# Splitting the second layer's up-weights at the layer boundary instead of through a copy in DRAM

### Which function is being tuned?

```python
x = x + L0_gnn(layernorm(x), adj)      # two batch norms
x = x + L0_ffn(layernorm(x))           # 8 experts, top 2, W1 [8,128,512], W2 [8,512,128]
x = x + L1_gnn(layernorm(x), adj)      # two graph products, then 4 LSTMs over windows of 1..4 tokens
x = x + L1_ffn(layernorm(x))           # 8 experts, top 2, again W1 and W2
# per expert:  h = gelu(x @ W1[e] + b1[e]);  out += w[:, e] * (h @ W2[e] + b2[e])
```

### What does the change do?

The 17 `v` steps become 8, one for each expert, and in the new order all stand between layer 0's last block and layer 1's first. Each loads the expert's float32 weights into one of two staging buffers and writes the halves straight into `W1h` and `W1l`. The DRAM copy and its semaphores are gone. `W2` and the bias `eb2` are loaded within step 1, thus before the load of expert 2. The place of most other steps in `ORDER` also changes; their number does not.

```diff
-ORDER = (... 841 marks; around layer 0's last block (the 170th x) and layer 1's first:
-   "...x..xz y........x .yyy.yx k x..."      (all 17 v earlier; blanks added here)
+ORDER = (... 836 marks; at the same place:
+   "...x.x .y..yvv..yvv..vv..vvy..xx ..."    (all 8 v)
...
-        W1_split = dram("W1_split", (2, P, E, H), F16)
...
-        wstage1 = area(H)
-        split1 = [area(H // 2).bitcast(F16) for _ in range(2)]
+        wstage1 = [area(H) for _ in range(2)]
...
 # SyncE
-            def split_weights(k):
-                e, use = divmod(k, 2)
-                if use:
-                    return
-                if e > 0:
-                    sp.wait_ge(weights_low, E + e)
-                    for low in range(2):
-                        sp.dma_start(W1_split[low][:, e - 1, :], split1[low]).then_inc(split_stored, 16)
-                if e < E:
-                    sp.dma_start(wstage1, fW1[1][e]).then_inc(expert1_loaded, 16)
-
-            def swap_weights():
-                sp.wait_ge(split_stored, 2 * 16 * E)
-                sp.wait_ge(up_done, 2 * NB0)
-                for low in range(2):
-                    sp.dma_start((W1l if low else W1h).rearrange("p e t c -> p (e t c)"),
-                                 W1_split[low].rearrange("p e h -> p (e h)")).then_inc(split_loaded, 16)
-                sp.wait_ge(down_done, NB0)
-                ... # W2, then eb2
+            def load_weights(e):
+                if e >= 2:
+                    sp.wait_ge(weights_low, E + e - 1)
+                sp.dma_start(wstage1[e % 2], fW1[1][e]).then_inc(swap_loaded[e % 2], 16)
+                if e == 1:
+                    sp.wait_ge(down_done, NB0)
+                    sp.dma_start(W2[:, :, :, :], fW2[1].rearrange("e (t p) d -> p e t d", p=P))\
+                      .then_inc(down_weights_loaded, 16)
+                    sp.wait_ge(result_ready, NB0)
+                    sp.dma_start(eb2[:, :, :], fb2[1].partition_broadcast(P)).then_inc(down_bias_loaded, 16)
...
 # TensorE, up(n)
                     if n == NB0:
-                        pe.wait_ge(split_loaded, 2 * 16)
+                        pe.wait_ge(weights_low, 2 * E)
...
 # ScalarE
-                    act.activation(split1[0], wstage1, ACT.Copy, scale=SC).then_inc(weights_high, 1)
+            def load_weights(e):
+                if e == 0:
+                    act.wait_ge(up_done, 2 * NB0)
+                high_half(1, e, wstage1[e % 2])     # waits for swap_loaded, writes W1h
...
 # VectorE
-                    stt(split1[1], wstage1, SC, split1[0], ALU.mult, ALU.subtract).then_inc(weights_low, 1)
+                    low_half(1, s[1], wstage1[s[1] % 2])   # waits for weights_high, writes W1l
```

More of the change, by code:

```diff
@@ L97, in leave @@
         self.base, self.k, self.i = self.base + self.per * count, 0, None
[L100 to L108, removed]
+ORDER = ("...................z............z........xxxxx..xzxzz...x..xxxx.z.xx..xxxxxxzx.x.xzxxx..xx....xx.y.."
+         "....y....x.x.x.xxx.xxxkxxx..x.xxx.xxxx.xxxkzxxxxxsxxx.x..x..xx.xxxx.xzx.x.xxzxxxxxxx.zxz.x.x.zzxxxx."
+         "xx.zxx.y...xyxx..x..xkx.xy.xkxyy.xy.sx.kxx.....x..xx..xxx....xx....x..xxx..xk..xxx..x..xxsx.xx..k..k"
+         ".x..xx..xx..xxxs.x.xxx....x..xxx..x..x..x..xxx.x.xx..x...x........x...x..x.x.xzxx..z.z...zxx..xxzz.x"
+         ".xx..x.x.y..yvv..yvv..vv..vvy..xx..xkxyyy..xxkxxxs.xkx....k.xx..x..xxx....xx....x..xxx..x..x..x..xxx"
+         ".xx...xxk..x..x.kxx...x.sxy.xx.xx.x.xz..zzs...x..xx..xzx..kx.x.xxx..x..xx..xxx..x.y...yx.xy.xx.x...."
+         "k.x..xx..xkx..x..xx..y..x..xxx..yx..x..x..xxx.xx...xx...x...x..x..x.x.xxzzxxs.xkxx....z.xxk..xx.zx.x"
+         "kx.y..x.xxxx..xyky..xx.xx.xxx..kxx..xx..xxy.x.xxx.x.xx..xx..xx...xxx.xxyxxxxkxxxkxzzxxxxxxyxxxxkxxxx"
+         "kyxxxxxxxxxxxxxyxykxkxxxxkyy.kkk")
 def main_steps():
@@ L144, in step_order @@
 def step_order():
-    def result_step(n):
-        return [("D", n)] + ([("SW",)] if n + 1 == NB0 else [])
     plan = []
@@ L155, in step_order @@
               "s": iter([("S", u) for u in range(UNITS)]),
-              "v": iter([("V", k) for k in range(2 * E + 1)])}
+              "v": iter([("V", e) for e in range(E)])}
     half, late = 0, None
@@ L162, in step_order @@
                 if late is not None:
-                    plan += result_step(late)
+                    plan.append(("D", late))
                     late = None
@@ L172, in step_order @@
             half += 1
-        if late is not None and mark in "ky":
-            plan += result_step(late)
+        if late is not None and mark in "kvy":
+            plan.append(("D", late))
             late = None
@@ L358, in graph_moe_kernel @@
         expert_loaded = sem("expert_loaded")
-        expert1_loaded = sem("expert1_loaded")
-        split_stored = sem("split_stored")
-        split_loaded = sem("split_loaded")
+        swap_loaded = [sem(f"swap_loaded{i}") for i in range(2)]
         down_weights_loaded = sem("down_weights_loaded")
@@ L604, in _ @@
                 elif s[0] == "V":
-                    split_weights(s[1])
-                elif s[0] == "SW":
-                    swap_weights()
+                    load_weights(s[1])
                 elif s[0] == "K" and s[1] >= NCH:
@@ L1038, in ln_root, with high_half @@
                 root(stat[:, 4, 0:ntiles], stat[:, 3, 0:ntiles], 1.0, 0.0)
[L1040 to L1044, removed]
+            def high_half(l, e, buf):
+                if l == 0:
+                    act.wait_ge(expert_loaded, 16 * (e + 1))
+                else:
+                    act.wait_ge(swap_loaded[e % 2], 16 * (e // 2 + 1))
+                scale = lng_s[:, bass.ds(e, 1)] if l == 0 else SC
+                act.activation(half_of_weights(e, 0), buf.rearrange("p (t c) -> p t c", t=HT), ACT.Copy, scale=scale)\
+                   .then_inc(weights_high, 1)
             def setup_and_graph0():
@@ L1087, in setup_and_graph0 @@
                     copy_hidden(2 * j + 1, 1)
-                    high_half(j, wstage)
+                    high_half(0, j, wstage)
                 copy_aggregate(NCH - 1, 1)
@@ L1091, in setup_and_graph0 @@
                 copy_hidden(NCH - 1, 1)
-                high_half(E - 1, wstage)
+                high_half(0, E - 1, wstage)
                 root(bnag[:, :, 1], bnag[:, :, 1], 1.0, 0.0)
@@ L1175, in gelu @@
                 last.then_inc(gelu_done, 1)
[L1177 to L1182, removed]
-                    act.activation(split1[0], wstage1, ACT.Copy, scale=SC).then_inc(weights_high, 1)
+            def load_weights(e):
+                if e == 0:
+                    act.wait_ge(up_done, 2 * NB0)
+                high_half(1, e, wstage1[e % 2])
             def normalise_unit(u):
@@ L1393, in pair @@
                     stats1(2 * j + 1)
-                    low_half(j, wstage)
+                    low_half(0, j, wstage)
                 normalise(0, 0)
@@ L1405, in graph0 @@
                 stats1(NCH - 1)
-                low_half(E - 1, wstage)
+                low_half(0, E - 1, wstage)
                 expert_bias()
@@ L1441, in graph0, with low_half @@
                 tt(bn2t[:, :], vec[:, R_BE2:R_BE2 + 1], bn2t[:, :], ALU.subtract).then_inc(norm2_ready, 1)
-            def low_half(e, buf):
-                dve.wait_ge(weights_high, e + 1)
-                stt(half_of_weights(e, 1), buf.rearrange("p (t c) -> p t c", t=HT), lng_s[:, bass.ds(e, 1)],
+            def low_half(l, e, buf):
+                dve.wait_ge(weights_high, E * l + e + 1)
+                scale = lng_s[:, bass.ds(e, 1)] if l == 0 else SC
+                stt(half_of_weights(e, 1), buf.rearrange("p (t c) -> p t c", t=HT), scale,
                     half_of_weights(e, 0), ALU.mult, ALU.subtract).then_inc(weights_low, 1)
[L1449 to L1452, removed]
-                    stt(split1[1], wstage1, SC, split1[0], ALU.mult, ALU.subtract).then_inc(weights_low, 1)
             def expert_bias():
@@ L1762, in _ @@
                 elif s[0] == "V":
-                    split_weights(s[1])
+                    low_half(1, s[1], wstage1[s[1] % 2])
                 elif s[0] == "K":
```

### Where does the old version spend its time?

How to read it: one execution, slowest core, us unless ns; L and a number is a source line. 1 busy time by engine, 2 the same in 40 slices (tenths; PEclk the granted TensorE clock), 3 DMA queues, 4 the chain that set the end, 5 groups by cost and what they waited for, 6 DMA issues and landing times.

```text
span 1246.1 us, 25709 instructions
## 1 busy us (share of the span) xinstructions
PE 1056.9 (85%) x7839; PEld 855.6 (69%) x7839; DVE 752.6 (60%) x2181; ACT 701.2 (56%) x1544; POOL 542.2 (44%) x600
## 2 busy tenths in 40 slices
PE   5988358968999898999888799888999979999890
PEld 4743247866887766768775577775876867898790
DVE  7857878636334855576855556686665785555132
ACT  3767255834566466566655466555756656655340
POOL 3036225765772750000077775037046327613764
PEclk9989569989999899999999899999999999999895
DMA  6159323444343421111235532112133423434552
GB/s 171 35 171 376 98 56 81 134 113 121 108 133 65 99 63 35 35 36 47 52 94 169 153 88 71 46 52 80 39 75 92 81 72 92 105 88 105 129 146 63
DMA packets 189036, 120.50 MB, mean 97 GB/s; under 512 B 110234, under 2 KB 170608, under 8 KB 188656
## 3 DMA queue, kind: packets, MB, share of 16 engines
q1 hardware_dynamic: 167792, 71.10, 22.7%
q0 software_dynamic: 21120, 47.81, 13.1%
HBM read 35.21 MB, written 60.42 MB: 77 GB/s over the span
## 4 chain that ended last, share of the span: by engine, by line
PE 55%; DVE 21%; POOL 9%; ACT 6%; issue 6%; DMA 3%; DVEq 0%; SPq 0%; ACTq 0%; POOLq 0%
PE ps L893 17%; POOL slots_in L686 6%; PE ps L877 4%; PE ps L878 4%; PE ps L879 4%; PE ps L960 3%; PE ps L789 3%; PE ps L962 3%; PE ps L961 3%; ACT hid L1223 2%; PE ps L754 2%; DVE x_tok L1637 2%; POOL arena L699 2%; PE ps L763 2%; PE ps L932 2%
## 5 line engine op out<-in xcount | busy, mean ns | idle before, releaser
L699 POOL DMA_INDIRECT arena<-slots_out,slot x256 | 249.4, 974 | 179.0 <-issue 121.0
L686 POOL DMA_INDIRECT slots_in<-hid,slot x208 | 206.3, 992 | 201.6 <-PE ps L879 101.5
L1223 ACT ACTIVATE hid<-ps,bsum 128x256 f32<-128x256 f32 (+2 forms) x312 | 154.7, 565 | 119.2 <-PE ps L972 87.0
L877 PE MATMUL ps<-hid,W1h 128*128 128x256 f16 x708 | 198.8, 281 | 18.8 <-DMA hid<-slots_in 17.5
L1172 ACT ACTIVATE arena<-ps,eb 128x256 f32<-128x256 f32 x356 | 143.2, 473 | 99.5 <-PE ps L879 98.3
L878 PE MATMUL ps<-hid,W1h 128*128 128x256 f16 x708 | 198.7, 281 | 0.0
L879 PE MATMUL ps<-hid,W1l 128*128 128x256 f16 x708 | 198.5, 280 | 0.0
L1172 ACT ACTIVATE hid<-ps,eb 128x256 f32<-128x256 f32 x352 | 141.3, 473 | 88.9 <-PE ps L879 87.7
L893 PE MATMUL ps<-W,arena 128*128 x1424 | 177.9, 279 | 6.1 <-DVE hid L1625 6.1
L893 PE MATMUL ps<-W,hid 128*128 x1408 | 174.1, 277 | 5.6 <-DVE hid L1625 5.0
L893 PEld LDWEIGHTS ps<-W,arena 128*128 128x128 f32 x1424 | 170.1, 196 | 8.7 <-issue 7.2
(11 more groups left out here) (251 smaller groups left out, 1872.8 us busy)
## 6 DMA issues: line engine op xcount, KB each, us to landing
slots_out<-hid SPq DMA_DIRECT2D x177, 128.0 KB
slots_in<-xl POOLq DMA_DIRECT2D x52, 256.0 KB, 10.6
arena<-in_L_ffn_W SPq DMA_DIRECT2D x16, 256.0 KB, 2.6
arena<-slots_out,slot POOLq DMA_INDIRECT x256
out<-x_tok SPq DMA_DIRECT2D x16, 256.0 KB
slots_in<-hid,slot POOLq DMA_INDIRECT x208
hid<-slots_in SPq DMA_TRANSPOSE x177
W_split<-arena SPq DMA_DIRECT2D x16, 128.0 KB
```

The lines of the kernel that those rows point to most:

```text
L686: pool.indirect_dma_start(slots_in[b], bass.IndirectOffsetOnAxis(ap=slot[:, l, k, t:t + 1], axis=0), lnh[t // 4][:, t % 4, :], None).then_ ...
L699: pool.indirect_dma_start(ygat[:, t % (4 * RINGC), k, :], None, slots_out[inst], bass.IndirectOffsetOnAxis(ap=slot[:, l, k, t:t + 1], axis ...
L877: mm(o, wh, b[:, 0:BLK], start=True, stop=False)
L1223: act.activation(gate[:, gt, 0:w], ps[:, gt, 0:w], ACT.Tanh, scale=(1.0 if gt == 2 else 0.5) / (SC * HSC), bias=bsum[:, (p - 1) * 4 + gt:( ...
```

### What were the times without the change?

| | |
|---|---|
| median of 3 | 1248.26 us (1247.27 to 1252.33) |
| profiled execution's own time | 1247.89 us |
| its span in the trace | 1246.1 us |
| TensorE matmul busy | 1056.9 us, 85% |
| VectorE busy | 752.6 us, 60% |
| ScalarE busy | 701.2 us, 56% |
| GpSimd busy | 542.2 us, 44% |
| DMA moved | 120.50 MB, 97 GB/s mean |
| chain that ended last, by engine | PE 55%, DVE 21%, POOL 9%, ACT 6%, issue 6%, DMA 3% |

### Faster or slower?

The kernel now needs 0.54% more time.

The changed kernel takes 1255.79 us (median of 5, 1254.24 to 1257.97) against 1248.45 us before (1247.27 to 1252.33): ratio 1.0054, 95% interval 1.0034 to 1.0073, so about 7 us slower.

The account below looks back on a forecast made before the run. At the layer boundary, where GpSimd leads the chain, TensorE was to wait 3 us for the load loop and 6 us behind splits, less 2 us given back: +7 us, so 1255 us, range 1243 to 1267.

Parts of the forecast that it names:

- the sum of +7 us: Whole kernel: about 3 us of TensorE waiting plus 6 us of delay from splits, less 2 us for work removed earlier.
- The old load has 11 us of slack: Layer boundary: the two 1 MB halves land at 683.6 us, the first layer-1 up-matmul starts at 694.5 us; no wait.
- removing the copy gives back 2 us: Before the boundary: sixteen 128 KB stores and the splits there go away beside a nearly full TensorE, giving 2 us.
- The load becomes a serial loop of 22 us: Boundary: four rounds of 4.05 us on two staging buffers, 16.2 us, plus about 6 us for down-weights queued ahead.
- TensorE waits about 3 us: Boundary: the load loop takes 22 us against the 19 us there now, so TensorE waits about 3 us.
- The splits and their waits for loads delay TensorE by half of the splits' 11.6 us of work, 6 us: Boundary: 8 splits on ScalarE and VectorE stand in program order between recurrent steps; about half delays TensorE, another 6 us.
- no row prices: Everything else: the new order can move the time some microseconds either way; no size was put in the sum.
- the way to the other side: Boundary: earlier scatters and four gathers relieve GpSimd, splits fall into idle time; about 1240 us; chance of faster 0.19.

### Why was the prediction right in its number, but not in its main step?

The forecast was 1255 us, slower, for 1255.79 us measured. The mechanism forecast for it carried only a part, and the sum of +7 us came out by terms that made up for each other: that the number fits is luck in part.

In what follows, "the boundary" is the stretch from the fourth LSTM step of the second layer's unit 3 to the last step of unit 4, on either side of which the kernels are compared; "the loop" is the eight loads and splits that now stand there.

- **Main cause.** The kernel is slower because layer 1's first steps wait longer at the boundary: the LSTM steps lose 7.2 us there. Two delays overlap in this time, and each was measured without the other. The first is the new order: with all up-weight loads and splits left out of the changed kernel, the same stretch still lost 7.1 us and the kernel was still 0.25% slower (ratio 1.0025, 1.0012 to 1.0039), of 0.54% in all. Routing of layer 1's first group ends at 631.4 instead of 623.0 us, GpSimd's 62 us of scatters follow, and the gathers that the next steps need start at 695.3 instead of 686.7 us. With the old order kept up to the boundary, and still no splits, the stretch lost nothing. The second is the loop: put into the old order, it made the kernel 0.89% slower (1.0072 to 1.0105), and the stretch lost 9.8 us.
- **The clock of TensorE is part of that price, and the forecast had no term for it.** From 668 to 740 us the granted clock was 0.93 of full speed before and 0.86 in the changed kernel, with and without the splits; its two levels are 2.4 and 1.2 GHz. The product that starts unit 4 took 3.69 us before, 5.38 us in the changed kernel and 6.72 us without its splits. With the old order up to the boundary, and no splits, the clock was 0.95 and the product took 3.69 us. What lowered the clock is not shown by a run of its own.
- **"The old load has 11 us of slack", and removing the copy gives back 2 us.** The first is right: no wait of TensorE for the two 1 MB loads is in the trace. For the second no trace shows a gain: with the loop in the old order the kernel stayed 0.9 to 1.7 us behind the kernel before, from the first LSTM step to the boundary.
- **"The load becomes a serial loop of 22 us."** Right in kind, too short: from the first load's issue (673.7 us) to the end of the last split (701.8 us) it took 28 us. The queueing behind the 2 MB of down-weights was foreseen; that SyncE would stand 7.41 us at the bias load's issue before it issued the third load was not. In the old order this issue, 8.31 us, and the 6.00 us until the third load's landing stand on the chain of waits themselves. The Trainium skill says of the rings behind one issuing engine (DMA: Bandwidth & Descriptors, section Queues, rings and completion order) that each DMA engine consumes descriptors in ring order. The third load agrees: the down-weights ahead of it landed 12.0 us after their issue at 674.9 us, so behind its own issue at 683.2 us, and it was used 5.9 us after its issue, against a median of 3.0 us to the landing of the eight.
- **"TensorE waits about 3 us" for the weights.** It did not wait for them: in the changed kernel its waits from 690 to 712 us are all for LSTM operations, the longest 6.9 us.
- **"The splits and their waits for loads delay TensorE by half of the splits' 11.6 us of work, 6 us."** This is the step that failed: it was priced by the work, and what costs is the loads with the waits for them. In the old order the loop cost 0.89%, but with the splits kept and only their loads left out the cost was 0.14% (-0.06 to 0.33%), not told from none, and the boundary lost 1.0 us instead of 9.8. The work fits into the idle time of ScalarE and VectorE between LSTM steps. What delays TensorE is a wait that stands in program order ahead of a step: ScalarE stood 8.9 us in one piece, and TensorE 10.8 us behind it. The Trainium skill says that these engines are strict FIFO (Perfetto Trace Analysis, section Tensor Engine Instruction, its closing note), and the timeline agrees: no LSTM operation of ScalarE passed the waiting split. In the changed kernel the longest such wait, 6.08 us, falls into time in which the boundary waits for GpSimd anyway; so here neither the work nor the wait shows in the boundary's loss, 7.2 us with the loop and 7.1 us without.
- **The new order was put at nothing, as "no row prices" it; and it was the way to the other side, by relieving GpSimd.** This term was missing from the sum. The order did cost: about 0.25%, without any splitting. GpSimd was not relieved; its scatters began 8.3 us later. The trace before had a row for it: GpSimd led the chain through the boundary (47% of it from 660 to 715 us), so the time at which routing releases it was the thing to look at.

Three things stay open. First, the loop's share within the new order. The ratios, 1.0054 with it and 1.0025 without, put it at some 3.6 us, with intervals that overlap; the traces put it at 0.1 us at the boundary, and show the two kernels 3.0 us apart already at the first LSTM step of layer 1, where they are still the same program. The kernel with the down-weights moved behind the last up-weight load is the same up to there too and had none of these 3 us in its trace, so single executions differ by that much. Second, where the order's 0.25% lies. With the old order up to the boundary the boundary got 7.1 us faster, but the kernel only 0.9 us (1251.09 against 1252.03 us). The new order had 18 matmuls more behind it on reaching the boundary, and got some microseconds back behind it; how much each part of the order gives and takes was not separated. Third, no run moved only the bias load or only the down-weights.

### What carries over to other kernels?

Splitting work between the steps of a latency-bound chain is cheap as long as its data lie there; a wait for a load, put in program order ahead of such a step, can cost its full length. In the old order 8 splits cost nothing that could be measured, and their loads about 9 us. Before small loads that somebody waits for, look at what the same engine issues ahead of them, and for how long. Moving large loads back can move the wait to the next transfer in the queue: with 2 MB and the bias load put last, a split waited less and the next block's tokens waited 7.9 us, and the kernel was 0.93% slower than before instead of 0.54%. Two delays at one boundary don't add: the new order alone lost 7.1 us there, the loop alone 9.8 us, both together 7.2 us. Before pricing a stall, look at what else ends last there and when it is released. And compare two orders only at places where they have done the same work.

### What did the runs show of the hardware?

- A 512 KB load of a bias row broadcast to 128 partitions held SyncE's queue for 7.41 us in the kernel after and 9.72 us before (5.29 to 11.54 us over the eight traces), while a 2 MB load issued just ahead of it held it for 0.78 us. Whatever SyncE issues next is late by that.
- A lower granted clock comes on top of the waiting: from 668 to 740 us it was 0.93 before and 0.86 in the kernel after, and the same 16 matmuls took 3.69 us before, 5.38 us after and 6.72 us in the new order without splits.
- Executions of one kernel spread by 5 us and more: 1244.82 to 1252.92 us over 23 of the kernel before. Two kernels that are the same for the first 670 us differ by 3 us in their traces at that point. A difference of 0.3% needs many executions.
- The place of small steps in the common order can matter more than their work: in the kernel with the old copy in the new order, 17 steps put in by count, the LSTM steps were 13.6 us late before the boundary was reached.
